# One block for token mixing and attention's start, with the role branch issued early and the last stage's weights loaded later

## The diff under test

- The mixing stage's input loads and two GpSimd sets of constants are in a short block of their own; the role is loaded and the branch taken behind it, and not behind the whole mixing stage.
- The rest of mixing stands in functions (`mix_sync`, `mix_pool`, `mix_pe`, `mix_act`, `mix_dve`) that the attention block calls first on each engine, so no meeting of the engines lies between them. The query and key projections run in `mix_pe`: the first 256 tokens before the last tile is turned, the others after it. Mixing uses PSUM banks 1 and 3, the turns 5 and 7.
- The 15 copies that spread the far bias are GpSimd's and not ScalarE's; the third of their parts lies in `bias_parts`.
- SP issues the stores of the far parts ahead of the near loads. `wfc2` and `wpj2` (1 MB each) are loaded by SP behind the reload of group 1 and not by ScalarE at the start; the near bias of group 1 and `uT` are moved likewise.
- |w| of these weights is four activations of ScalarE after the exponential of index 4, and not VectorE operations in mixing; GpSimd's sums of them follow.
- The five V products stand before the maxima and use pair 0. The 12 other extra products stand from the exponential of index 12 on and take the three pairs in turn with the other events.

```diff
+        with nc.Block(no_gpsimd_drain=True) as block:
             @block.sync
             def _(sp):
                 sp.dma_start(ws, t["ws"]).then_inc(mix_in, 16)
...
+        role = nc.values_load(t["role"], min_val=0, max_val=1)
...
+        def mix_sync(sp):
+            sp.wait_ge(strips_out, n_strip)
+            for n, skew in enumerate((skew_k, skew_q)):
+                src = strips[:, n * STRIP:(n + 1) * STRIP].unsqueeze(1).to_broadcast([H, COPIES, STRIP])
+                sp.dma_start(skew, src).then_inc(skew_out, 16)
+            for part in range(3):
+                sp.wait_ge(far_spread, (part + 1) * NT)
+                sp.dma_start(far_dram[:, 3 + part * NT:3 + (part + 1) * NT, :], far_p[part])\
+                  .then_inc(far_out, 16)
+            sp.wait_ge(skew_out, 32)
+            sp.wait_ge(zeroed, 1 + NG)
+            load_near(sp, 0)
...
+            for part in range(3):
+                pool.wait_ge(far_chain, 2 * part + 1)
+                for a in range(NT):
+                    pool.tensor_copy(far_p[part][:, a, :].rearrange("p (c k) -> p c k", k=P),
+                                     far_parts[:, part, a * NT:(a + 1) * NT].unsqueeze(2)
+                                     .to_broadcast([H, NT, P])).then_inc(far_spread, 1)
...
+            def query_key(a, z):
+                for u, (side, c) in enumerate(qk):
+                    col = side * E + c * P
+                    for lo, hi in ((a, min(z, 512)), (512, z)):
+                        if lo < hi:
+                            for k in range(KC):
+                                last = pe.matmul(pair[u][:, lo:hi], wqkv[:, k, col:col + P], y_ft[:, k, lo:hi],
+                                                 start=k == 0, stop=k == KC - 1)
+                    if z == L:
+                        last.then_inc(qk_full, 1)
+
+            pe.wait_ge(wqkv_ready, 1)
+            pe.wait_ge(turned_out, 1 + FIRST_TOKENS // P)
+            query_key(0, FIRST_TOKENS)
+            turn_next(NT - 1)
+            pe.wait_ge(turned_out, NT)
+            query_key(FIRST_TOKENS, L)
...
-        role = nc.values_load(t["role"], min_val=0, max_val=1)
         with nc.If(role == 0):
             layers(list(range(NT - 1)), list(range(NT - 1)))
...
-    extras = ([("sum", 0, i) for i in range(3)] + [("rank_in", 0, 0)] + [("v", 0, i) for i in range(NT)]
-              + [("rank", 0, i) for i in range(2 * KC)])
-    events = [x for n, e in enumerate(events) for x in ([e, extras[n]] if n < len(extras) else [e])]
-    extra_bank = {e: 6 + n % 2 for n, e in enumerate(extras)}
+    extras = ([("sum", 0, i) for i in range(3)] + [("rank_in", 0, 0)] + [("rank", 0, i) for i in range(2 * KC)])
+    FIRST_EXTRA, ABS_AT = 12, 4
+    at = [n for n, e in enumerate(events) if e[0] == "exp"][FIRST_EXTRA]
+    events = events[:at] + [x for n, e in enumerate(events[at:]) for x in (extras[n:n + 1] + [e])]
...
             sp.wait_ge(prep["far_out"], 16 * 4)
-            sp.dma_start(prep["uT"], t["uT"]).then_inc(prep["rank_in"], 16)
+            sp.wait_ge(mix["mixed"], NT - 1)
             for g in range(SLOTS):
                 load_far(g)
             store(0)
...
             load(1)
+            sp.wait_ge(mix["turned"], NT)
+            sp.dma_start(prep["uT"], t["uT"]).then_inc(prep["rank_in"], 16)
+            prep["load_near"](sp, 1)
+            for dst, src in ((prep["wfc2"][:, :, :], t["wfc2"]), (prep["wpj2"][:, :, :], t["wpj2"])):
+                sp.dma_start(dst, src).then_inc(mix["ternary_in"], 16)
             for done in parts_out:
                 sp.wait_ge(done, 32)
-            prep["load_near"](sp, 1)
             load(2)
...
+            mix["pe"](pe)
+            pe.wait_ge(ones_set, 1)
+            for i in range(NT):
+                if i == 0:
+                    pe.wait_ge(parts_done, 1)
+                if i >= 2:
+                    pe.wait_ge(v_out, i - 1)
                 for k in range(KC):
-                    last = matmul_wide(pe, pair[u], wqkv[:, k, col:col + P], y_ft[:, k, :],
-                                       k == 0, k == KC - 1)
-                last.then_inc(qk_full, 1)
+                    last = pe.matmul(v_bank(i), y_ft[:, k, i * P:(i + 1) * P], wqkv[:, k, 2 * E:3 * E],
+                                     start=k == 0, stop=k == KC - 1)
+                last.then_inc(v_full, 1)
...
+            def take_abs():
+                act.wait_ge(mix["ternary_in"], 32)
+                for c in range(4):
+                    w = prep["wfc2"][:, c, :] if c < KC else prep["wpj2"][:, 4 * c - 8:4 * c - 4, :]\
+                        .rearrange("p c o -> p (c o)")
+                    act.activation(prep["wabs"][:, c, :], w, ACT.Abs).then_inc(abs_done, 1)
+
...
                     act.activation(probs[n % NP][:, 0:tokens], slot(e)[:, 0:tokens], ACT.Exp).then_inc(exp_done, 1)
+                    if n == ABS_AT:
+                        take_abs()
```

More of the change, by code:

```diff
@@ L315, in program @@
         far_p = [arena[STRIP_ROW:STRIP_ROW + H, a:a + far_words].bitcast(BF16).rearrange("p (a b) -> p a b", a=NT)
-                 for a in (at1, at1 + far_words, at_free)]
+                 for a in (at1, at1 + far_words)]
+        far_p.append(bias_parts[:, :, :, :].rearrange("p h s x -> p (h s x)")[STRIP_ROW:STRIP_ROW + H, 0:NT * L]
+                     .rearrange("p (a b) -> p a b", a=NT))
         assert at1 + 2 * far_words <= hid_words - KC * E - 64
@@ L408, in keep_turned @@
                            ACT.Copy).then_inc(turned_out, 1)
[L410 to L430, removed]
@@ new lines, in program @@
+        consts_in, mix_in, txt_in, w2_dve, w2_pool, strips_full, strips_out, far_chain, far_spread, mixed, mixed_out, \
+            turned, turned_out, mix_chain = (signal(f"mix_{n}") for n in (
+                "consts_in", "mix_in", "txt_in", "w2_dve", "w2_pool", "strips_full", "strips_out", "far_chain",
+                "far_spread", "mixed", "mixed_out", "turned", "turned_out", "chain"))
+        x_in = [signal(f"mix_x_in{i}") for i in range(img_tiles)]
+        turns = (turned, turned_out)
@@ new lines, in program, with mix_bank @@
+        norm = Norm(small, 0, h, [signal(f"mix_{n}") for n in Norm.NAMES])
+        order = [NT - 1, *range(NT - 1)]
+        pieces = [(a, min(512, words - a)) for a in range(0, words, 512)]
+        n_strip = 2 * STRIP // 512
+        strip_banks = [pair[2][STRIP_ROW:STRIP_ROW + H, 0:512], pair[1][STRIP_ROW:STRIP_ROW + H, 512:1024]]
+        def mix_bank(i):
+            return psum[:, 512 * (1, 3)[i % 2]:512 * (1, 3)[i % 2] + E]
+        MIX_TURNS = (5, 7)
+        qk = [(0, 0), (1, 0), (0, 1), (1, 1)]
@@ L437, in _ @@
                     sp.dma_start(xt[:, i, :, :], t["x"][i]).then_inc(x_in[i], 16)
[L439 to L453, removed]
+            @block.scalar
+            def _(act):
+                act.dma_start(tab, t["table"]).then_inc(consts_in, 16)
+                act.dma_start(onehot, t["onehot"]).then_inc(consts_in, 16)
+                act.dma_start(h[:, NT - 1, :], t["txt"]).then_inc(txt_in, 16)
+                act.dma_start(ident[:, :], t["ident"]).then_inc(ident_in, 16)
+                act.dma_start(wqkv[:, :, :], t["wqkv"]).then_inc(wqkv_in, 16)
+                act.preload_act_table_set("natural_log_exp_and_others")
             @block.gpsimd
             def _(pool):
-                mix_weights(pool, range(ND // 2, ND), w2_pool)
                 pool.memset(ones, 1.0).then_inc(ones_set, 1)
@@ L467, in _ @@
[L467 to L534, removed]
-                dve.wait_ge(strips_out, len(pieces))
-                far = Chain(dve, far_chain)
-                left = strips[:, 2 * STRIP:]
-                for part in range(3):
-                    far(dve.tensor_copy(far_parts[:, part, :], left))
-                    if part < 2:
-                        far(dve.tensor_tensor(left, left, far_parts[:, part, :], ALU.subtract))
-                for n, i in enumerate(order):
-                    if n:
-                        dve.wait_ge(mixed_out, i + 1)
-                    else:
-                        dve.wait_ge(txt_in, 16)
-                    norm.stats(dve, step, [i])
-                    if n:
-                        norm.apply(dve, step, [order[n - 1]], n - 1, y_tok)
-                    if n == 2:
-                        dve.wait_ge(wqkv_in, 16)
-                        dve.tensor_scalar(wqkv[:, :, 0:E], wqkv[:, :, 0:E], DH ** -0.5, None, ALU.mult)\
-                           .then_inc(wqkv_ready, 1)
-                    for c in {3: (0, 1), 4: (2, 3)}.get(n, ()):
-                        dve.wait_ge(ternary_in, 32)
-                        w = wfc2[:, c, :] if c < KC else wpj2[:, 4 * c - 8:4 * c - 4, :]\
-                            .rearrange("p c o -> p (c o)")
-                        dve.scalar_tensor_tensor(out=wabs[:, c, :], in0=w, scalar=-1.0, in1=w,
-                                                 op0=ALU.mult, op1=ALU.max).then_inc(abs_done, 1)
```

(131 more changed lines are left out.)

77 lines of the change are left out of this document (35 added, 42 removed).

## What the kernel has to compute

```python
h = einsum('bhid,oi,od->bho', x, weighted_sum, weight)        # token mixing, x is (4, 512, 256, 4)
h = concatenate([h, txt], axis=1)                             # 640 tokens of 256 channels
h = h + attention(layernorm(h))     # 16 heads, scores + relative position bias, softmax, projection
h = h + spiking_mlp(layernorm(h))
h = h + state_space(layernorm(h))
h = h + ternary_mlp(layernorm(h))   # the last stage; its weights are:

def _bitlinear(x, w_latent):
    scale = clip(mean(abs(w_latent), axis=1, keepdims=True), 1e-05, None)
    tern = clip(round(w_latent / scale), -1.0, 1.0)
    return x @ (tern * scale).T
# h_up = _bitlinear(x, w_fc) + gate * (x @ v.T @ fast_b.T @ u.T)
```

## Where the time went without the edit

| what | before |
|---|---|
| median of 3 runs (lowest to highest) | 421.91 us (420.48 to 423.03) |
| the profiled execution, its own time | 421.94 us |
| span of its slowest core / of all cores | 420.1 us / 408.7 to 420.1 us |
| PE, DVE, ACT, POOL busy in the span | 266.8, 260.3, 173.9, 188.0 us |
| DMA | 26.49 MB in 17204 packets |
| granted TensorE clock of that core, mean | 0.801 |

### One profiled run, no edit

How to read it: one execution, slowest core, us unless ns; L and a number is a source line. 1 busy time by engine, 2 the same in 40 slices (tenths; PEclk the granted TensorE clock), 3 DMA queues, 4 the chain that set the end, 5 groups by cost and what they waited for, 6 DMA issues and landing times. The chain is left out here.

```text
span 420.1 us, 4418 instructions; the slowest of 8 cores (408.7 to 420.1 us)
## 1 busy us (share of the span) xinstructions
PE 266.8 (64%) x1434; PEld 147.1 (35%) x1434; DVE 260.3 (62%) x569; ACT 173.9 (41%) x340; POOL 188.0 (45%) x135
## 2 busy tenths in 40 slices
PE   0882073099677687688899689994386332018637
PEld 0571031053132332243334356883143020017526
DVE  0739014067979778768845270299724799999740
ACT  1085015044143363274597433222245848369011
POOL 0802050119999999991000215140012739668302
PEclk9997568588589699799999999999578555555868
DMA  6997833876730007603000000000000000000000
GB/s 139 324 241 88 225 79 118 208 158 145 167 70 0 0 19 134 206 33 117 1 2 2 2 1 0 2 1 0 0 25 2 0 0 1 0 0 1 2 1 12
DMA packets 17204, 26.49 MB, mean 63 GB/s; under 512 B 6316, under 2 KB 13020, under 8 KB 16660
## 3 DMA queue, kind: packets, MB, share of 16 engines
q1 hardware_dynamic: 16084, 22.79, 23.0%
q10 hardware_dynamic: 1088, 3.33, 2.6%
HBM read 21.61 MB, written 4.56 MB: 62 GB/s over the span
## 5 line engine op out<-in xcount | busy, mean ns | idle before, releaser
L1225 DVE CUSTOM_DVE_ANT_0 psum<-psum,bias_q 128x640 f32<-128x640 f32 x80 | 65.4, 837 | 35.8 <-PE psum L231 35.4
L1322 ACT ACTIVATE arena<-psum 128x640 f32<-128x640 f32 x60 | 40.9, 703 | 40.6 <-DVE psum L1243 37.0
L231 PE MATMUL psum<-arena 114*128 114x512 bf16 (+1 forms) x160 | 39.2, 341 | 21.3 <-DMA arena<-qk_dram 16.8
L1436 POOL TENSOR_TENSOR bias_k<-bias_q,arena 128x512 f32<-128x512 f32 x28 | 35.9, 1301 | 21.9 <-ACT bias_q L1608 17.0
L1169 PE MATMUL psum<-arena 114*128 114x128 bf16 (+3 forms) x152 | 35.4, 303 | 14.9 <-ACT arena L1322 10.8
L1495 PE MATMUL psum<-arena,picks 96*128 96x128 bf16 (+1 forms) x58 | 15.3, 388 | 44.8 <-DVE bias_k L1436 31.8
L1717 DVE TENSOR_TENSOR_SCAN late<-psum,bias_k 128x512 f32<-128x512 f32 x32 | 37.2, 1206 | 7.8 <-POOL bias_k L1436 7.7
L1243 DVE TENSOR_TENSOR psum<-psum,bias_k 128x384 f32<-128x384 f32 (+1 forms) x60 | 31.3, 527 | 15.3 <-PE psum L1169 15.3
L1602 ACT ACTIVATE psum<-arena,a_rep 128x512 f32<-128x512 f32 (+1 forms) x64 | 32.3, 531 | 17.9 <-DVE late L1717 17.0
L1191 PE MATMUL psum<-arena 128*32 128x512 f32 (+1 forms) x240 | 30.7, 467 | 0.9 <-ACT y_ft L1322 0.9
L213 POOL TENSOR_TENSOR arena<-arena 128x384 f32<-128x384 f32 (+2 forms) x24 | 15.9, 664 | 34.1 <-ACT arena L206 33.8
(11 more groups left out here) (163 smaller groups left out, 605.8 us busy)
## 6 DMA issues: line engine op xcount, KB each, us to landing
bias_q<-skew_q SPq DMA_DIRECT2D x16, 192.0 KB, 4.9
bias_k<-skew_k SPq DMA_DIRECT2D x16, 144.0 KB, 5.7
arena<-in_x SPq DMA_DIRECT2D x4, 512.0 KB, 14.6
qk_dram<-arena SPq DMA_DIRECT2D x4, 480.0 KB, 7.7
arena<-qk_dram SPq DMA_DIRECT2D x8, 240.0 KB
arena<-qk_dram SPq DMA_DIRECT2D x8, 160.0 KB
wfc<-in_wfc ACTq DMA_DIRECT2D x1, 1024.0 KB, 14.9
wpj<-in_wpj ACTq DMA_DIRECT2D x1, 1024.0 KB, 17.9
```

What stands on the lines that cost most here:

```text
L231: last = pe.matmul(out[:, a:min(a + 512, n)], lhsT, rhs[:, a:min(a + 512, n)], start=start, stop=stop)
L1225: dve.tensor_tensor_reduce(out=slot(e)[:, 0:L], in0=slot(e)[:, 0:L], in1=bias_q[:, w0:w0 + L], scale=1.0, scalar=LOWEST, op0=ALU.add, op1= ...
L1322: act.activation(probs[n % NP][:, 0:tokens], slot(e)[:, 0:tokens], ACT.Exp).then_inc(exp_done, 1)
L1436: return eng.tensor_tensor(scan_input(u), b, x, ALU.mult)
```

## Timing with the edit

The kernel now needs 1.2% more time.

The changed kernel took 427.75 us (median of 4 runs, 426.43 to 428.77) against 422.22 us before on the same chip: a ratio of 1.0123, 95% interval 1.0088 to 1.0158. It is slower by 1.2%, where 3% less was forecast. Executions in which one die ran at a lower clock are left out of the times, ratios and spans from here on.

The account below looks back on a forecast made before the run. GpSimd's chain of ternary weights was taken as the limit. Gains of 17 and 7 us less 9 made about 15; with up to 3 us lost to the chain, 421.9 - 14 gave 408 us, with 399 to 417 at 8 in 10.

Parts of the forecast that it names:

- up to 3 us are lost there: End of the attention: GpSimd's late chain and its loads meet an attention ending near 216 us, costing up to 3 us.
- the prediction's own sum: Slowest core: 17 us from the earlier first maximum plus 7 from cheaper maxima minus 9 among the exponentials, about 15 gained.
- a chain that ends at 206 to 211 with 8 us of loads behind it: GpSimd's ternary weights: estimated end at 206 to 211 us, then perhaps 8 us more for the loads that wait.
- The chain's start "at 112 to 117": GpSimd's ternary weights: start moves from 96.18 to 112 to 117 us, because the sums wait for exponential 12.
- The first split "from 38 to 40": First query/key unit, between mixing and attention: split from 38 to 40 us and not 60.27, some 21 earlier.
- The first maximum "17 earlier": Start of the maxima: at 64 to 68 us and not 83.68, 17 earlier, with late weights out of the queue.
- The early branch: Role branch taken ahead of mixing: 1 to 3 us, counted within the estimate for the first maximum.
- all these transfers go through one queue: Before the first maximum: skew stores, near loads, stores and reloads of the parts share one queue, so not all 21 us arrive.
- The maxima "about 7 us" cheaper: Stretch of the maxima, 24.30 us with VectorE busy 17.28: about 7 us come off as other products leave it.
- "8 to 10 back" among the exponentials: Exponentials: 12 products and four |w| must share slots and ScalarE there, giving back 8 to 10 us.
- The way to a slower kernel: Code fetch while inputs fill queues, reloads behind near loads, GpSimd chain past 130 holding attention: 425 us, slower at 0.06.

## Review

### Why the prediction was wrong

**Main cause.** The changed kernel took 427.75 us and not 422.22, because the change starts GpSimd's chain of ternary weights 37 us later (on core 0 at 130.02 us, before at 93.00), and on the role 0 cores its end holds the next stage, which on core 0 begins 9.9 us behind the last value tile of the attention and not 0.4. With the chain cut by seven operations alone, the median core of role 0 took 414.7 us and not 423.6; with the last stage's weights, |w| and the sums early again, 408.8 (before the change: 408.3). A second cost keeps role 1 from gaining, and its median core went from 418.9 to 422.6 us: the branch in front of mixing. With mixing in a block of its own and the branch behind it, the median core of role 1 took 417.1 us. Either undoing alone left the kernel slower than before (424.59 and 427.18 us), as the other set of cores then ended last; both together gave 419.81 us, a ratio of 0.9940 (0.9917 to 0.9962).

Step by step:

- **Only role 1 was reckoned.** The prediction set the late chain against one attention only, "that would end near 216, so up to 3 us are lost there", and took the slowest core of before for the slowest of after. Role 0, with four fifths of the attention and the whole chain, was 10 us faster and therefore left out; it has the least room for a later chain. This is the step that failed worst: the loss of "up to 3 us" was 9.5 us of waiting for the chain on core 0, of the 15.8 us by which its next stage began later. The 216 doesn't follow from the prediction's own sum either. For core 5 that sum gives 239.27 less 15, about 224, where a chain that ends at 206 to 211 with 8 us of loads behind it costs nothing; for core 0 it gives 213.97 less 15, about 199, where the same chain and loads (214 to 219) take back all of the gain.
- **The chain's start "at 112 to 117".** It starts at 133.2 on core 5 and 130.0 on core 0. |w| was ready for GpSimd's sums at 117.0, the sums took 6.8 us, and the products that wait for exponential 12 ended 9.4 us after those. The late start was foreseen as the limit, and mis-sized by 16 to 21 us there and 13 to 18 on core 0.
- **The first split "from 38 to 40", some 21 us earlier.** It came at 46.99 us on core 5, 13.3 earlier. The last tile was still normalised at 41.34 us, as before (41.35), since mixing started later; with the branch behind mixing it was normalised at 31.39.
- **The first maximum "17 earlier", at 64 to 68.** It came 3.7 us earlier on core 5, at 79.94, and 1.9 in the mean of role 1; this is the largest missing term on role 1. The early branch was put at 1 to 3 us; VectorE began mixing 7.4 us later on core 5 (17.1 and not 9.7), 9.8 in the mean of role 1, and 3.6 on core 0. The skewed strips of the position bias are then stored later (21.77 us; with the branch behind mixing, 10.70), the near loads follow them, and the stores of the query and key parts stand right behind the near loads and take 11.2 us. With mixing in a block of its own and the branch behind it, the first maximum came at 73.50 (on core 5). The prediction said that all these transfers go through one queue, and that holds; but their order matters little: with the stores ahead of the near loads it was 1.6 us earlier in the mean of role 1, in one run, and no earlier on core 5. How much of the late start is the load of the role, the branch or the fetch of code was not separated.
- **The maxima "about 7 us" cheaper:** right. They took 15.8 us on core 5 and not 23.3.
- **"8 to 10 back" among the exponentials:** right for core 5, where the time from the last maximum of the first group of heads to the last value tile was 141.0 us and not 131.1, 9.9 more; in the mean of role 1 it was 11.6 more, and 19.9 on core 0. The count of products was wrong (eight, not twelve), and the reason was incomplete: it named shared slots and ScalarE, but between 130 and 150 us PE was the engine at work, for 19.60 of 20 us and at a mean granted clock of 0.66. Moving the low-rank products back among the maxima, in the kernel with both costs undone, gave 12.3 us between the last maximum and the values of the first group, and cost 4.6 in the maxima. The four low-rank pairs took 2.07 us each there; before the change, at the full clock, 1.12. Role 0 has more to pay: from its last maximum to the values of the first group it took 67.9 us and not 44.8, partly because the near bias of the second group had not landed. Behind its first maxima VectorE waits for that transfer for 7.0 us on core 0, and for 3.3 on core 5 (timeline of after, core 5):

```profile
100.76 0.83 DVE L1269 CUSTOM_DVE_ANT_0 psum<-psum,bias_q 128x640 f32<-128x640 f32 x1 [3.33 <-DMA bias_k<-skew_k]
```

- **The way to a slower kernel** came close to what happened (a costly branch while the inputs fill the queues, a chain past 130 us that holds the attention) with 425 us and a chance of 0.06; its third part, reloads behind the near loads, was worth little. The chance was too low: the order of the issues stood in the diff, and only role 0's end was missing to see the chain bind.

For role 1 the terms add up. On core 5: 3.7 and 7.5 us gained, 9.9 lost, 1.3 net, and GpSimd begins the next stage at 237.98 and not 239.27; but VectorE's first sum there comes at 241.5 as before (241.6), and the span is 420.2 and not 420.1. In the mean of role 1: 1.9 and 7.5 gained, 11.6 lost, so the last value tile is 2.2 us later. Reading core 5 alone hides that loss.

### What to carry to other kernels

When cores of one program do different work, take the end of every role against the thing that is moved: here the chain of 93.8 us, put off by 37, bound first on the role with the least other work, though that role had time to spare. Before a task is moved from a stretch where an engine waits to one where it works, ask what clock and which buffers it will meet there; the low-rank products were cheaper here among the maxima than among the exponentials. And one gain on some cores is not to be seen until the other cores' loss is taken away: look at the spans by role before a part of a change is judged.

### What the runs showed of the hardware that was not expected

**Loading the role and branching while the input transfers fill the DMA engines was dear, and not equally for both sides.** With the branch behind mixing, VectorE's first operation started at 6.34 us on core 5 and 8.53 on core 0; with it in front, at 17.07 on the side of `Else` and 12.02 on that of `If`. Over the four kernels with the branch in front it was 14.1 to 19.9 us on the cores of role 1 and 8.5 to 12.0 on those of role 0; over the three with the branch behind mixing, 6.3 to 9.7 on all cores. The windows view of core 5 after:

```profile
6.00:12.00 6.00, 0.00 (x0) 0.00 (x0) 0.00 (x0) 0.00 (x0) 0.00 (x0) 1.00 1.01 334
```

For six microseconds no engine worked, and the DMA engines were busy throughout. The Trainium skill says on its page "Runtime: NRT & Kernel Launch", section "Instruction fetch mechanics", that a taken branch to code outside the window at hand forces a fetch by DMA before execution goes on. The trace agrees in kind: the instruction queues moved nine packets in the first 18 us, and in the six above the DMA engines moved 334 GB/s in all. That the fetch waited behind them was not measured by itself.

**A small VectorE operation can last as long as the GpSimd operation beside it.** Before, on core 5:

```profile
108.12 2.38 POOL L1064 TENSOR_TENSOR late<-wfc,late 128x1024 f32<-128x1024 f32 x1
108.33 2.21 DVE L1235 CAST mparts<-small 128x20 bf16<-128x20 f32 x1
```

After, with GpSimd idle there:

```profile
97.00 0.19 DVE L1279 CAST mparts<-small 128x20 bf16<-128x20 f32 x1
```

The same cast of 20 columns took 2.21 us and ended at 110.54, with GpSimd's operation (110.50); alone it took 0.19 us. The Trainium skill's page "SBUF — State Buffer", section "Who interferes with whom", says that a VectorE instruction in a two-port mode, which a cast can enter, and one of GpSimd lock each other out, the later one until the other has ended. The trace agrees, by a factor of 12 on this operation. Before the change five casts of core 5 behind the first maximum took 0.9 to 2.2 us each, with it three took 0.5 to 2.2. What this costs in the end was not measured.
